# A graph network of four layers: features packed by rank with one-hot matmuls instead of a scatter

## The diff under test

In the prologue, rows are counted in 14 steps of 7 blocks as they land, with a ring of three steps. For each block VectorE makes a one-hot window from the nodes' places, TensorE multiplies the untransposed features (and the nodes' numbers) with it, and ScalarE copies the result to `xTr` in SBUF at a column taken from a register; the numbers go into a row twice, once at the place for nodes with edges and once at that for nodes without. The scatter into `hid` and its reload go; `edges_sum0` multiplies the packed blocks by the first layer's weights in 25 batches of up to four blocks. The accumulator `acc0` starts from x instead of zero, by a DMA from DRAM to DRAM, and the first node stage no longer loads x; the DMAs that start the accumulators move from ScalarE's queue to SyncE's. In `edges_attend2` ScalarE widens before it collects, and VectorE's four merges of a quad are interleaved with its other steps, each of which was cut in two (spreads and scores).

```diff
+def starts_of_block(nc, of, b):
+
+
+    nc.engines[mybir.EngineType.Activation].nop(nofuse=True)
+    why = "a block's first rank, and where its window among the nodes without edges begins: both count nodes"
+    return nc.values_load_multi_w_load_instructions(of[0:1, b, :], engines=[mybir.EngineType.Activation], min_val=0, max_val=NP - P, skip_runtime_bounds_check_because=why)[1]
...
-        w0, b0, xT, hid = m.sb("w0", [P, D]), m.sb("b0", [P, D]), m.sb("xT", [P, 2, XB * P]), m.sb("hid", [P, NB, HW])
+        rows, junk = m.sb("rows", [P, RING, STEP, P], I32), m.sb("junk", [P, P])
+        x_rows, window = m.sb("x_rows", [P, RING, STEP, D]), low_hot
+        id_row = m.sb("id_row", [1, WIDE])
...
+            def load_x(n):
+                if n >= RING:
+                    sp.wait_ge(packed_made, STEP * (n - RING + 1))
+                sp.dma_start(x_rows[:, n % RING, :, :], by_step(a["x"], n)).then_inc(x_in[n % RING], 16)
+
+            def begin_sums(n):
+                sp.dma_start(by_step(t["acc0"][0:NP, :], n), by_step(a["x"], n)).then_inc(zeroed, 16)
+                for k in range(1, ACCS):
+                    sp.dma_start(by_step(t[f"acc{k}"][0:NP, :], n), zero[:, :].rearrange("p (b f) -> p b f", f=D)).then_inc(zeroed, 16)
+
+            sp.wait_ge(zero_made, 1)
+            for k in range(ACCS):
+                sp.dma_start(t[f"acc{k}"][NP:NP + P, :], zero[:, 0:D]).then_inc(zeroed, 16)
...
+            for n in range(RING):
+                load_x(n)
+            begin_sums(0)
...
+            for n in range(1, STEPS):
+                begin_sums(n)
+                if n + RING - 1 < STEPS:
+                    load_x(n + RING - 1)
...
+            sp.wait_ge(ids_placed, 2 * NB)
+            sp.dma_start(t["oldrow"].rearrange("o (b p) -> o b p", p=P), id_row[:, 0:NP].rearrange("o (b p) -> o b p", p=P)).then_inc(ids_out, 16)
...
-            for q in range(QB):
-                if q >= 2:
-                    pe.wait_ge(hid_used, q - 1)
-                for b in range(q * QUAD, min(NB, (q + 1) * QUAD)):
-                    c, at = divmod(b, XB)
-                    pe.wait_ge(xT_in[c % 2], 16 * (c // 2 + 1))
-                    mm = pe.matmul(hid_ps[q % 2][:, (b % QUAD) * D:(b % QUAD + 1) * D], xT[:, c % 2, at * P:(at + 1) * P], w0[:, :], start=True, stop=True)
-                mm.then_inc(hid_made, 1)
-            pe.wait_ge(has_made, 1)
-            pe.matmul(cnt_ps[:, 0:NB], upper[:, :], has[:, :], start=True, stop=True)
-            pe.matmul(cnt_ps[:, P:P + NB], ones[:, :], has[:, :], start=True, stop=True).then_inc(has_summed, 1)
+            for n in range(STEPS):
+                pe.wait_ge(has_made, made(n))
+                of = slice(n * STEP, (n + 1) * STEP)
+                pe.matmul(cnt_ps[:, of], upper[:, :], has[:, of], start=True, stop=True)
+                pe.matmul(cnt_ps[:, P + n * STEP:P + (n + 1) * STEP], ones[:, :], has[:, of], start=True, stop=True).then_inc(has_summed, 1)
+                pe.wait_ge(x_in[n % RING], 16 * (n // RING + 1))
+                for b in range(n * STEP, (n + 1) * STEP):
+                    pe.wait_ge(window_made, made(b))
+                    if b >= 2:
+                        pe.wait_ge(packed_used, b - 1)
+                    pe.matmul(packed_ps[b % 2][:, 0:P], x_rows[:, n % RING, b % STEP, :], window[:, b % WINDOWS, :], start=True, stop=True)
+                    pe.matmul(packed_ps[b % 2][0:1, P:2 * P], nid[:, b:b + 1], window[:, b % WINDOWS, :], start=True, stop=True).then_inc(packed_made, 1)
...
-            for k in range(ACCS):
-                act.dma_start(t[f"acc{k}"][NP:NP + P, :], zero[:, 0:D]).then_inc(zeroed, 16)
-                for n in range(STEPS):
-                    act.dma_start(by_step(t[f"acc{k}"][0:NP, :], n), zero[:, :].rearrange("p (b f) -> p b f", f=D)).then_inc(zeroed, 16)
+            for c in range(0, WIDE, STEP * D):
+                cleared = act.copy(xTr[:, c:min(WIDE, c + STEP * D)], zero[:, 0:min(WIDE, c + STEP * D) - c])
+            cleared.then_inc(x_placed, 1)
...
+            for n in range(STEPS):
+                if n == STEPS // 2:
+                    turn_last()
+                act.wait_ge(starts_made, made(n))
+                for b in range(n * STEP, (n + 1) * STEP):
+                    full, empty = starts_of_block(nc, starts_at, b)
+                    act.wait_ge(packed_made, made(b))
+                    act.wait_ge(x_placed, made(b))
+                    act.copy(xTr[:, bass.ds(full, P)], packed_ps[b % 2][:, 0:P]).then_inc(x_placed, 1)
+                    if b > 0:
+                        act.wait_ge(ids_placed, 2 * b)
+                    act.copy(id_row[:, bass.ds(full, P)], packed_ps[b % 2][0:1, P:2 * P]).then_inc(ids_placed, 1)
+                    act.wait_ge(ids_placed, 2 * b + 1)
+                    act.copy(id_row[:, bass.ds(empty, P)], packed_ps[b % 2][0:1, P:2 * P]).then_inc(ids_placed, 1)
+                    act.wait_ge(ids_placed, 2 * b + 2)
+                    act.wait_ge(x_placed, made(b) + 1)
+                    act.nop(nofuse=True).then_inc(packed_used, 1)
...
-            pool_wait(pool, hid_done, 1)
-            pool_wait(pool, newid_made, 1)
-            for b in range(NB):
-                pool.indirect_dma_start(out=t["hid"][:, :], out_offset=bass.IndirectOffsetOnAxis(ap=keep.newid[:, b:b + 1], axis=0), in_=hid[:, b, :], in_offset=None).then_inc(scattered, 16)
-            pool_wait(pool, scattered, 16 * NB)
+                n = b // STEP
+                if b % STEP == 0 and n >= RING:
+                    pool_wait(pool, one_counted, STEP * (n - RING + 1))
+                pool.indirect_dma_start(out=rows[:, n % RING, b % STEP, :], out_offset=None, in_=a["dst_tiles"][:, :], in_offset=bass.IndirectOffsetOnAxis(ap=tile_ix[:, b:b + 1], axis=0)).then_inc(rows_in[n], 16)
+            for n in range(STEPS):
+                pool_wait(pool, rows_in[n], 16 * STEP)
...
+            def count(n):
+                v.wait_ge(rows_in[n], 16 * STEP)
+                for b in range(n * STEP, (n + 1) * STEP):
+                    v.tensor_scalar(junk[:, :], rows[:, n % RING, b % STEP, :], nid[:, b:b + 1], 0.0, ALU.is_equal, ALU.add, accum_out=counted[:, b:b + 1]).then_inc(one_counted, 1)
+                    v.wait_ge(one_counted, made(b))
+
+            def number(n):
+                of = slice(n * STEP, (n + 1) * STEP)
+                before_in_block, in_block = cnt_ps[:, of], cnt_ps[:, P + n * STEP:P + (n + 1) * STEP]
+                after(v.tensor_tensor(has[:, of], counted[:, of], hist[:, of], ALU.add))
+                v.tensor_scalar(has[:, of], has[:, of], 0.0, None, ALU.is_gt).then_inc(has_made, 1)
+                v.wait_ge(has_summed, made(n))
+                after(v.tensor_tensor_scan(up_to[:, of], ones[:, 0:STEP], in_block, up_to[:, n * STEP - 1:n * STEP] if n else 0.0, ALU.mult, ALU.add))
+                v.tensor_scalar(spare[:, of], has[:, of], flip[:, 0:1], flip[:, 1:2], ALU.mult, ALU.add)
+                after(v.tensor_tensor(first_rank[:, of], up_to[:, of], in_block, ALU.subtract))
+                after(v.tensor_tensor(place[:, of], spare[:, of], before_in_block, ALU.add))
+                v.tensor_copy(starts_at[:, of, 0], first_rank[:, of])
+                v.tensor_tensor(starts_at[:, of, 1], first_rank[:, of], after_empty[:, of], ALU.add).then_inc(starts_made, 1)
+
+            def windows(n):
+                for b in range(n * STEP, (n + 1) * STEP):
+                    if b >= WINDOWS:
+                        v.wait_ge(packed_made, made(b - WINDOWS))
+                    v.tensor_scalar(window[:, b % WINDOWS, :], place_row[:, :], place[:, b:b + 1], None, ALU.is_equal).then_inc(window_made, 1)
+
+            for n in range(STEPS):
+                count(n)
+                number(n)
+                windows(n)
...
+        BATCHES, BATCHES_FIRST, BATCHES_PER_QUAD = -(-NB // QUAD), 5, 3
+
+        def batch_blocks(i):
+
+            return range(i * QUAD, min(NB, (i + 1) * QUAD))
+
+        def batches_of(n, j):
+
+            if not isinstance(n, int) or n > 1:
+                return range(0)
+            lo = BATCHES_FIRST + BATCHES_PER_QUAD * (QUADS * n + j)
+            return range(min(BATCHES, lo), min(BATCHES, lo + BATCHES_PER_QUAD))
...
-            sp.dma_start(tab[:, 0:NB, :], t["hid"][:, 0:D].rearrange("(b p) f -> p b f", p=P)).then_inc(tab_in, 16)
...
+            def multiply(i):
+                if i >= 1:
+                    pe.wait_ge(tab_made, 1 + i)
+                for c, b in enumerate(batch_blocks(i)):
+                    mm = pe.matmul(tab_ps[:, c * D:(c + 1) * D], xTr[:, b * P:(b + 1) * P], w0[:, :], start=True, stop=True)
+                mm.then_inc(tab_multiplied, 1)
+
+            for i in range(BATCHES_FIRST):
+                multiply(i)
+            pe.wait_ge(tab_made, 1 + BATCHES_FIRST)
...
+                for i in batches_of(n, j):
+                    multiply(i)
+                if len(batches_of(n, j)):
```

(81 more changed lines are left out.)

57 lines of the change are left out of this document (24 added, 33 removed).

## The computation

```python
hidden = x @ W.T + b                       # layer 0
msgs = edge_weight[:, None] * hidden[dst]  # edge_index = stack([src, dst]); rows come from dst
out = segment_sum(msgs, src)               # ... and go to src
x = layernorm(x + out)
m = relu(concat(x[src], x[dst], edge_weight1) @ W_msg + b_msg)              # layer 1
x = layernorm(x + x @ W_res + relu(concat(x, segment_sum(m, dst)) @ W_upd + b_upd))
scores = einsum('ehc,ehc->eh', q[dst], k[src]) / sqrt(C)   # layer 2
ex = exp(scores - segment_max(scores, dst)[dst])
out = segment_sum(v[src] * ex / segment_sum(ex, dst)[dst], dst)
x = layernorm(x + out + x @ Wr + br)
m = (x @ weight[r] + bias[r])[src]         # layer 3: r is the edge's type, 0 to 3
x = layernorm(x + x @ weight[4] + bias[4] + segment_max(m, dst))   # 0 where no edge comes in
```

## Where the time went without the edit

| what | value |
|---|---|
| time, median of 3 runs | 10159.15 us (10153.86 to 10162.07) |
| the profiled execution's own time | 10156.16 us |
| its span | 10154.4 us |
| busy PE / DVE / ACT / POOL | 6705.6 / 4996.9 / 3427.6 / 7504.6 us |
| prologue | about 0 to 364 us |
| edges_sum0 | about 364 to 3310 us |
| first node stage (window 3250 to 3530 us) | DMA 216 GB/s, DVE busy 153.6 of 280 us |
| edges_attend2 (window 5750 to 7600 us) | PE 1444.0, DVE 1484.4, ACT 957.2, POOL 1399.0 of 1850 us |

### Its profile

How to read it: one execution, slowest core, us unless ns; L and a number is a source line. 1 busy time by engine, 2 the same in 40 slices (tenths; PEclk the granted TensorE clock), 3 DMA queues, 4 the chain that set the end, 5 groups by cost and what they waited for, 6 DMA issues and landing times. The chain is left out here.

```text
span 10154.4 us, 187362 instructions
## 1 busy us (share of the span) xinstructions
PE 6705.6 (66%) x44374; PEld 5816.4 (57%) x44374; DVE 4996.9 (49%) x10177; ACT 3427.6 (34%) x11766; POOL 7504.6 (74%) x6864
## 2 busy tenths in 40 slices
PE   1355555555554499999998677777777655555554
PEld 1244444444443288888886477777776455555554
DVE  3244444444443633333334688888776533333333
ACT  0122222222221244444443255555554233333333
POOL 4688888888888477777775577777775677777776
PEclk6677777777776799999999899999998877777777
DMA  6344444444444854444444466666665432222322
GB/s 195 76 53 55 53 55 53 55 55 53 55 53 49 257 138 133 131 133 133 131 133 128 148 183 182 183 182 180 180 179 148 153 81 81 81 79 81 81 78 77
DMA packets 1029034, 1150.38 MB, mean 113 GB/s; under 512 B 309753, under 2 KB 763324, under 8 KB 1028640
## 3 DMA queue, kind: packets, MB, share of 16 engines
q0 software_dynamic: 429632, 591.51, 29.7%
q1 hardware_dynamic: 547654, 531.76, 17.6%
q10 hardware_dynamic: 51648, 25.96, 0.9%
HBM read 820.56 MB, written 328.04 MB: 113 GB/s over the span
## 5 line engine op out<-in xcount | busy, mean ns | idle before, releaser
L436 POOL DMA_INDIRECT acc<-edge_sums,edge_ix x1568 | 2420.6, 1544 | 535.9 <-issue 300.4
L819 POOL DMA_INDIRECT edge_rows<-kv,edge_ix x1568 | 1531.0, 976 | 509.1 <-issue 440.5
L819 POOL DMA_INDIRECT edge_rows<-types,edge_ix x1568 | 1488.4, 949 | 491.3 <-issue 469.0
L819 POOL DMA_INDIRECT edge_rows<-a,edge_ix x1568 | 1479.8, 944 | 496.7 <-issue 461.2
L476 PE MATMUL edge_sum_psum<-edge_weighted,edge_equal 128*128 128x128 f32 x3136 | 517.7, 318 | 1347.0 <-ACT edge_weighted L492 1346.7
L476 PEld LDWEIGHTS edge_sum_psum<-edge_weighted,edge_equal 128*128 128x128 f32 x3136 | 470.8, 230 | 1362.7 <-issue 1362.2
L963 DVE TENSOR_TENSOR edge_spread<-edge_rel,edge_place_psum 128x512 f32<-128x512 bf16 x784 | 503.6, 684 | 1213.5 <-PE edge_msg_psum L907 1196.2
L465 PE MATMUL edge_row_psum<-edge_tab,edge_spread 128*128 x6272 | 931.1, 309 | 0.0
L465 PEld LDWEIGHTS edge_row_psum<-edge_tab,edge_spread 128*128 128x128 f32 x6272 | 853.0, 218 | 109.2 <-issue 109.2
L1036 PE MATMUL edge_in_psum<-keep_ident,edge_rows 128*128 128x128 f32 x1568 | 331.8, 348 | 841.4 <-DMA edge_rows<-types,edge_ix 837.4
L904 PEld LDWEIGHTS edge_msg_psum<-rows_tab,edge_spread 128*128 128x128 f32 x6272 | 773.1, 194 | 192.8 <-issue 192.8
(11 more groups left out here) (191 smaller groups left out, 13420.7 us busy)
## 6 DMA issues: line engine op xcount, KB each, us to landing
edge_rel<-rel SPq DMA_DIRECT2D x196, 512.0 KB
hot<-edge_hot SPq DMA_DIRECT2D x392, 256.0 KB
edge_hot<-hot SPq DMA_DIRECT2D x392, 256.0 KB
edge_rel<-rel SPq DMA_DIRECT2D x392, 128.0 KB
edge_far<-far SPq DMA_DIRECT2D x98, 512.0 KB
acc<-pro_zero ACTq DMA_DIRECT2D x56, 448.0 KB
acc<-edge_sums,edge_ix POOLq DMA_INDIRECT x1568
node_in<-acc SPq DMA_DIRECT2D x56, 448.0 KB
```

The costliest lines, as they stand in the source:

```text
L436: pool.indirect_dma_start(out=t[f"acc{e % ACCS}"][:, :], out_offset=bass.IndirectOffsetOnAxis(ap=ix[:, h, e:e + 1], axis=0), in_=sums[:, h ...
L819: pool.indirect_dma_start(out=self.rows[:, h, e, :], out_offset=None, in_=table[:, :], in_offset=bass.IndirectOffsetOnAxis(ap=self.ix[:, h ...
```

## Measured

Run time went down by 1.6%.

| what | before | after |
|---|---|---|
| time, median of 4 runs each | 10156.51 us (10151.73 to 10162.07) | 9992.97 us (9989.28 to 9995.49) |
| ratio, with its 95% interval | | 0.9839 (0.9821 to 0.9856) |
| the profiled execution: time, span | 10156.16, 10154.4 us | 9995.02, 9993.2 us |

The kernel is 163.5 us faster. The page after shows these rows for the groups of the earlier trace rows; columns as there.

What follows compares the result with a forecast made beforehand. It took the kernel as bound by a serial start ahead of GpSimd's unchanged row of adds. Savings of 85 us at the start, 15 in the node stage and 15 in attention made 115 us: 10,045 us, between 9,975 and 10,110.

Steps and rivals of the forecast that it cites:

- its main reason: First sum stage: GpSimd's adds, about 2,950 us, stay unchanged, so whatever moves the first add from 409.6 us moves the end.
- The start's term: Start of the kernel: packing on chip instead of scatter and reload brings the first add near 324 us, 85 us saved.
- ScalarE's chain of three copies a block: Start: three copies a block, each waiting for the one before, 2.0 us a block, 196 us in all, become the limit.
- The list of what is removed: Start: the 98 scatters, their landing and the table's reload go away.
- 158 us of gathering: Start: GpSimd's gathering of count rows still takes 98 times about 1.6 us, to about 182 us.
- 2,950 us of adds: First sum stage: 1568 GpSimd adds of 1.544 us and 0.34 us idle, left alone by the change.
- The way it could have ended slower: Start: 3.8 us a block, nothing gained in two later stages: first add near 500 us, time near 10,250 us.
- The node stage: 15 us forecast: First node stage: 14 loads of 448 KB fewer, at most 30 us, taken as 15 us.
- Attention was the wrong step: Attention: reordering relieves VectorE and ScalarE, but GpSimd's 1568 gathers fill 2,040 us by themselves; 15 us gained.

## Review

### Why the forecast held, and where it was off

The forecast was 10,045 us, between 9,975 and 10,110; the time is 9992.97 us, inside that range, a gain of 163.5 us where 114 were expected. The direction and its main reason were right. One term was much too small: attention gave 49 us more than was taken for it, which is nearly the whole difference.

**The main cause of the gain is the earlier first add, 81 of the 161 us of span.** GpSimd's 1568 adds of the first sum stage follow each other from the first to the last in 2,900 us whatever comes before (2897.4 us before, 2900.6 after), so that the end moves with the first add, which moved from 409.6 to 328.9 us. It moved because blocks are now packed by TensorE and ScalarE as their rows are counted, where before a count of all rows, the scatter and the reload came one after the other. The changed kernel with attention left in its old orders took 10061.5 us against 10165.0; that gain of 103.5 us holds this start, the node stage's 19 us and a few us whose place is not shown.

**The start's term, 85 us, was right in size: 80.7 measured.** The step was that ScalarE's chain of three copies a block becomes the limit, at an estimated 2.0 us a block from 56 to 252 us. It took 2.04 us a block, to 255.8 us, but that the mean fits is partly luck: the chain by itself needs 1.56 us a block, with all its register loads and waits on itself, and the other 48 of its 200 us are spent where it is held up, mostly in the first blocks of a step of seven and mostly, by the trace, by TensorE. The stage opened at 260 us where about 267 was taken, and its first add came 68.9 us later where 57 was taken, so two small errors cancelled in part. The list of what is removed had no place for one thing: VectorE counted all rows only after it had added the last bias, a serial stretch of 38 us from 185 to 223 us. The kernel before, with that counting alone moved forward, has its first add 33 us earlier and took 10135.7 us against 10165.0. So the term's size was right while its account left out where 33 of the 81 us came from. Two sums counted a wait ahead of a row's first operation as part of the row: 158 us of gathering holds 23.1 us before the first gather, which its start at 23.5 us holds already, and 2,950 us of adds holds the 57.6 us before the first add. Neither set the forecast.

**The way it could have ended slower did not come.** It supposed 3.8 us a block; a block took 1.56 us inside a step and 2.04 on the mean.

**The node stage: 15 us forecast, 18.6 measured.** The piece from the last add to the next gather fell from 228.8 to 210.2 us. The step gave the gain to the loads alone. The stage lost both 14 loads of 448 KB and 14 adds of 1.09 us on VectorE; which one set the time stays open.

**Attention was the wrong step: 15 us forecast, 64 measured.** The step was that GpSimd's 1568 gathers fill 2,040 us by themselves, all but 69 us of it work or issue, so that VectorE and ScalarE could be relieved without much effect. Two things are wrong in it.

First, the work was taken as fixed, and it is not. The mean gather took 976 ns before and 955 after, 33.4 us in all, where like gathers in the two other stages took 944 and 949 before already, a hint that the excess could be taken out. What lengthened them was VectorE's work beside them, above all its two spreads of 128x512, comparisons that make one-hot matrices for TensorE and stood back to back. In the kernel before, between 6000 and 6600 us, 88 of 470 gathers took over 0.97 us (1.09 us on the mean), and each of the 88 ran at the same time as a spread, where of all gathers about a third did; with the spreads set apart it was 39 of 477, 36 of them beside a spread. Over the whole stage of the kernel before, 282 of the 283 long gathers end at one of three fixed times after the end of a spread, as the last section shows. With the changed kernel's spreads put back to back and one merge moved for it, the gathers took 18.3 us more and the kernel 14 to 19. With VectorE's new order alone on the old kernel, the stretch of gathers fell from 2024.9 to 1982.8 us, nearly the whole gain of that stretch.

Second, the sum of the gathers ends with the last gather, and the stage does not. Behind it the last quads still went through a loop in which TensorE reduces a quad, ScalarE collects the result and widens the next quad's exponentials. It took 4.7 to 6.4 us a quad, 46.6 us from the last gather to the last merge; afterwards it was down to 2.8 us a quad, and 27.5 us in all. This comes with ScalarE's new order: on the old kernel the gap from the last gather to the next stage's first stayed at 253.9 us with VectorE's order alone (252.3 before), and fell to 236.8 with ScalarE's alone and to 233.6 with both. TensorE then waited 0.75 us between the last reductions instead of 2.65, and the granted clock of that stretch was 1.00 instead of 0.71.

The two orders alone, on the old kernel, took 10091.4 us against 10160.8. They are not two gains that add: ScalarE's order alone made the kernel 93 us slower, 10254.2 us, because the stretch of gathers grew by 125.6 us while only the end behind it became shorter. Why it grew is argued from waits and was not tested.

### What to carry to other kernels

Where one engine's row of like operations sets a stage's time, compare the mean of one in this stage with that of the same operation elsewhere before calling it fixed: of the excess, here 976 against 944 ns over 1568 operations or 50 us, a neighbour's order gave back 33. Then ask what still runs after the row's last operation, because a loop over engines that was hidden behind the row becomes visible there. And where a change has orders on two engines, run each alone: one of the two may cost more than both together give, as here, where one lost 93 us and both gained 69.

### What the runs showed of the hardware

Gathers by GpSimd's indirect DMA became longer beside VectorE's spreads, and spreads beside gathers. In the kernel before (timeline, columns as above):

```profile
6503.31 0.95 POOL L819 DMA_INDIRECT edge_rows<-kv,edge_ix  x1 [0.30 <-issue]
...
6508.94 1.07 DVE L1316 TENSOR_SCALAR edge_spread<-edge_rel,keep_iota 128x512 f32<-128x512 bf16 x2
...
6509.67 1.16 POOL L819 DMA_INDIRECT edge_rows<-kv,edge_ix  x1 [0.30 <-issue]
```

and in the changed kernel, with the spreads apart:

```profile
6499.26 0.49 DVE L1410 TENSOR_SCALAR edge_spread<-edge_rel,keep_iota 128x512 f32<-128x512 bf16 x1 [0.49 <-DMA edge_rel<-rel]
...
6499.68 0.94 POOL L914 DMA_INDIRECT edge_rows<-kv,edge_ix  x1 [0.30 <-issue]
6499.79 0.48 DVE L1413 TENSOR_SCALAR edge_spread<-edge_rel,keep_iota 128x512 f32<-128x512 bf16 x1
...
6503.43 0.95 POOL L914 DMA_INDIRECT edge_rows<-kv,edge_ix  x1 [0.30 <-issue]
...
6504.01 0.61 DVE L1410 TENSOR_SCALAR edge_spread<-edge_rel,keep_iota 128x512 f32<-128x512 bf16 x1
```

The gather that met the end of the pair of spreads took 1.16 us, another without one 0.95; in the second cut a gather beside a whole single spread took 0.94. So an overlap is not enough: between 6000 and 6600 us of the kernel before, 29 of the 57 gathers that shared 0.5 to 0.8 us with a spread took over 0.97 us. What the long ones share is where they end. Over the whole stage of the kernel before, 283 of the 1568 gathers took over 0.97 us (in hundredths), and 282 of these ended 0.82, 0.42 or 0.12 us after the end of a spread, to 0.01 us; above, the pair ends at 6510.01 and the gather at 6510.83. Of the 105 shorter gathers during which a spread ended, 7 did. It shows the other way round too: a spread mostly took 0.48 us, and each of the 185 that took over 0.52 us in the kernel before ended 1.19 to 1.20 us after the start of a gather. Above, the spread of 0.61 us ends 1.19 us after the gather at 6503.43 began. In the changed kernel 93 of the 116 long gathers end so (with 0.29 us as a fourth distance); the other 23 met no spread, and what lengthened them is open.

The Trainium skill says in "SBUF — State Buffer", section "Who interferes with whom", that VectorE and GpSimd share a pair of ports to SBUF, that `tensor_scalar` can take it, and that whoever issues first keeps it for its whole instruction while the other is blocked. This case's trace agrees with that: the long gather ends a fixed 0.82 us after the spread, as if it had stood at one place of its course until the spread was over. That its delay, 0.2 us here, is less than a spread's 0.48 is no contradiction, because only the part of the spread that is left then is waited for.

A far larger case stands in the start of the kernel before, where VectorE ran operations with 2048 elements in each partition, a scan among them:

```profile
26.09 1.23 DVE L324 TENSOR_SCALAR pro_starts<-pro_starts 98x2048 f32<-98x2048 f32 x1
...
26.47 1.67 POOL L281 DMA_INDIRECT pro_rows<-in_dst_tiles,pro_tileix  x1 [0.30 <-issue]
27.35 4.42 DVE L325 TENSOR_TENSOR_SCAN pro_rank<-pro_starts 98x2048 f32<-98x2048 f32 x1
...
28.45 4.08 POOL L281 DMA_INDIRECT pro_rows<-in_dst_tiles,pro_tileix  x1 [0.30 <-issue]
```

The gather beside the scan took 4.08 us and ended 0.76 us after it; the one beside the `TENSOR_SCALAR` took 1.67 us and ended, like the long ones above, 0.82 us after it (27.32 to 28.14). These are single rows; no run tested them.
